# A language-model tower on one core: reciprocal roots with one Newton step and one third-order step, and beta added to the residual before the normed rows come

**Profiler page.** One profiled execution on the slowest core, in us unless ns is written; L12 is line 12 of the kernel. 1 busy time (PEld: TensorE's weight loads), 2 busy tenths in 40 slices (PEclk: granted clock), 3 DMA queues, 4 the chain that ended last, 5 costly groups with the idle time before them and its releaser, 6 DMA issues.

```text
span 1514.5 us, 25806 instructions
## 1 busy us (share of the span) xinstructions
PE 1405.1 (93%) x7898; PEld 953.4 (63%) x7899; DVE 766.8 (51%) x2481; ACT 645.6 (43%) x1286; POOL 466.4 (31%) x505
## 2 busy tenths in 40 slices
PE   7999998999999999999978999998999999799994
PEld 6788887666676676676635555554555555466663
DVE  5466676500000000010467788887879787555443
ACT  1343433312212211212365665646575656454553
POOL 5436623220000000003156242433433121116555
PEclk9999999999999999999999999999999999999997
DMA  6401101434323423423011310101012013215331
GB/s 227 110 15 50 34 29 34 156 110 137 123 87 119 141 87 110 150 87 101 15 57 32 122 44 29 43 29 44 29 43 71 1 43 112 78 58 170 93 88 39
DMA packets 74288, 119.04 MB, mean 79 GB/s; under 512 B 10114, under 2 KB 56945, under 8 KB 73042
## 3 DMA queue, kind: packets, MB, share of 16 engines
q1 hardware_dynamic: 58754, 81.14, 16.9%
q0 software_dynamic: 15440, 36.73, 7.3%
HBM read 81.91 MB, written 41.07 MB: 81 GB/s over the span
## 4 chain that ended last, share of the span: by engine, by line
PE 73%; DVE 11%; issue 7%; ACT 5%; POOL 2%; DMA 1%; DVEq 0%; POOLq 0%; ACTq 0%; SPq 0%
PE banks L1601 15%; PE banks L1590 14%; PE banks L1389 5%; PE banks L1678 4%; PE banks L516 4%; PE banks L1692 4%; PE banks L1448 4%; PE banks L1424 4%; PE banks L1401 3%; PE banks L533 2%; PE banks L574 2%; PE banks L584 2%; PE banks L542 2%; PE banks L1457 1%; PE banks L1490 1%
## 5 line engine op out<-in xcount | busy, mean ns | idle before, releaser
L1601 PE MATMUL banks<-lin_w_area,all_big 128*128 128x256 f32 x1024 | 225.7, 381 | 2.4 <-ACT all_big L1894 1.9
L1590 PE MATMUL banks<-lin_xT_area,lin_w_area 128*128 128x512 f32 x512 | 223.6, 593 | 2.4 <-ACT lin_xT_area L1903 1.4
L1894 ACT ACTIVATE all_big<-banks,all_b1T 128x512 f32<-128x512 f32 x128 | 87.8, 687 | 320.0 <-PE banks L1590 320.0
L1601 PEld LDWEIGHTS banks<-lin_w_area,all_big 128*128 128x128 f32 x1024 | 193.2, 190 | 32.6 <-issue 5.6
L1590 PEld LDWEIGHTS banks<-lin_xT_area,lin_w_area 128*128 128x128 f32 x512 | 96.8, 190 | 117.4 <-issue 92.7
L1755 ACT ACTIVATE lin_w_area<-banks,all_f_shift,all_f_scale 128x512 f32<-128x512 f32 x128 | 99.8, 779 | 142.8 <-PE banks L1389 141.4
L2300 DVE TENSOR_TENSOR lin_y_area<-banks,lin_b_area 128x256 f32<-128x256 f32 x64 | 27.2, 425 | 194.7 <-PE banks L1601 194.7
L1317 POOL DMA_DIRECT2D out_moe<-lin_y_area x16 | 12.3, 768 | 367.3 <-issue 367.3
L1401 PEld LDWEIGHTS banks<-lin_w_area 64*128 64x128 f32 x512 | 41.2, 187 | 130.5 <-issue 104.0
L1401 PE MATMUL banks<-lin_w_area 64*128 64x256 f32 x512 | 92.4, 432 | 32.3 <-DVE lin_x_area L2060 32.1
L2053 DVE TENSOR_TENSOR lin_w_area<-lin_w_area 128x512 f32<-128x512 f32 x128 | 113.3, 885 | 10.1 <-ACT lin_w_area L1757 6.4
(11 more groups left out here) (331 smaller groups left out, 2555.7 us busy)
## 6 DMA issues: line engine op xcount, KB each, us to landing
lin_w_area<-in_L_ffn_W_dram SPq DMA_DIRECT2D x32, 1024.0 KB, 7.9
rows_moe<-lin_w_area SPq DMA_DIRECT2D x8, 1024.0 KB, 12.6
lin_x_area<-rows_moe SPq DMA_DIRECT2D x16, 512.0 KB, 9.3
out_moe<-lin_y_area POOLq DMA_DIRECT2D x16, 512.0 KB, 9.0
lin_xn<-rows_moe SPq DMA_DIRECT2D x39, 128.0 KB, 2.1
all_big<-in_L_ffn_expert_w_dram SPq DMA_DIRECT2D x8, 512.0 KB, 7.6
lin_y_area<-all_h SPq DMA_DIRECT2D x8, 512.0 KB, 3.8
lin_late_area<-in_L_ffn_expert_w_dram SPq DMA_DIRECT2D x8, 512.0 KB, 6.2
```

What stands on the lines that cost most here:

```text
L1590: ins = pe.matmul(H_BANKS[n % 2], W1[q][:, k, n * P:(n + 1) * P], mxT[q][:, k, :], start=k == 0, stop=k == DC - 1)
L1601: ins = pe.matmul(Y_BANKS[t % 2][:, 0:D], hT[q][:, k, t * P:(t + 1) * P], W2[q][:, k, :], start=k == 0, stop=k == HC - 1)
L1894: act.activation(hT[q][:, n, :], H_BANKS[n % 2], ACT.Gelu, bias=c.b1T[:, bass.ds(e * HC + n, 1)])\
```

**Timings so far.**

| what | us |
|---|---|
| time, median of 3 runs | 1514.41 (1512.95 to 1519.16) |
| profiled execution: its own time | 1516.45 |
| profiled execution: span | 1514.5 |
| PE busy | 1405.1 (93%) |
| DVE busy | 766.8 (51%) |
| ACT busy | 645.6 (43%) |
| POOL busy | 466.4 (31%) |
| chain that ended last: PE, DVE, issue, ACT | 73%, 11%, 7%, 5% |
| PE idle before L1401, put down to DVE's mask L2060 | 32.1 |
| PE's mean granted clock | 0.981 of full speed |

**Task.**

```python
def _layernorm(x, axis=-1, eps=1e-05):
    m = jnp.mean(x, axis=axis, keepdims=True)
    v = jnp.var(x, axis=axis, keepdims=True)
    return (x - m) / jnp.sqrt(v + eps)
...
# linear attention: the features of q and k need every head's length
nrm = jnp.linalg.norm(z, axis=-1, keepdims=True)
zn = z / jnp.maximum(nrm, 1e-12)
...
# second mixture of experts, top 1, with a norm at its end
he = jax.nn.gelu(jnp.einsum('end,edh->enh', xe, expert_w1), approximate=False)
ye = jnp.einsum('enh,ehd->end', he, expert_w2)
out = jnp.einsum('end,ne->nd', ye, onehot) * top_val[:, None]
mu = jnp.mean(out, axis=-1, keepdims=True)
var = jnp.mean((out - mu) ** 2, axis=-1, keepdims=True)
out = (out - mu) * jax.lax.rsqrt(var + LN_EPS) * ln_gamma + ln_beta
...
h = _L0_tok_ref(x, ...)
h = h + _L0_attn_ref(_layernorm(h), ...)
h = h + _L0_ffn_ref(_layernorm(h), ...)
h = h + _L1_attn_ref(_layernorm(h), ...)
h = h + _L1_ffn_ref(_layernorm(h), ...)
```

**Modification.** A new function `rsqrt_end` takes a third-order step (4 operations). Every reciprocal root is now the guess, one Newton step and this step, 9 operations where there were 11; the number under the root is scaled by 64/9 in an operation that was there already. Of the lengths, the first part (unit 7) keeps its operations and the second (unit 8) has 4 where it had 6. In `finish`, POOL adds beta to the residual rows in place as soon as these are loaded (a new wait on `rest_loaded`), and then adds that sum to the scaled rows when they come; before it added the residual to the scaled rows and then beta.

```diff
--- before.py
+++ after.py
@@ -62,9 +62,9 @@
 LN_EPS = 1e-5
 ATT_SCALE = 1.0 / D ** 0.5
 EMB_SCALE = float(D) ** 0.5
-RSQRT_MAGIC = 0x5F3759DF
+RSQRT_MAGIC, RSQRT_SCALE = 0x5F3759DF, 64.0 / 9.0
 EXP_LO, EXP_HI = 2.061153622438558e-09, 485165195.4097903
-FRONT_STEPS, LINEAR_STEPS, POST_STEPS = 82, 158, 21
+FRONT_STEPS, LINEAR_STEPS, POST_STEPS = 78, 146, 19
 
 
 def turn(j, p):
@@ -120,11 +120,20 @@
     step.run(dve.scalar_tensor_tensor(out, tmp, 1.5, out, ALU.add, ALU.mult))
 
 
+def rsqrt_end(dve, step, out, val, tmp):
+
+
+    step.run(dve.tensor_tensor(tmp, out, out, ALU.mult))
+    step.run(dve.tensor_tensor(tmp, tmp, val, ALU.mult))
+    step.run(dve.scalar_tensor_tensor(tmp, tmp, -10.0 / 3.0, tmp, ALU.add, ALU.mult))
+    step.run(dve.scalar_tensor_tensor(out, tmp, 5.0, out, ALU.add, ALU.mult))
+
+
 def rsqrt(dve, step, out, val, tmp):
 
     rsqrt_guess(dve, step, out, val)
-    for _ in range(3):
-        rsqrt_refine(dve, step, out, val, tmp)
+    rsqrt_refine(dve, step, out, val, tmp)
+    rsqrt_end(dve, step, out, val, tmp)
 
 
 def scope(nc, ctx, prefix):
@@ -290,7 +299,7 @@
     for n in range(PT):
         step(dve.bn_aggr(w.mv[:, n, :], w.stats[:, n, :]))
     step.wait()
-    step.run(dve.tensor_scalar(w.var[:], w.mv[:, :, 1], LN_EPS, None, ALU.add))
+    step.run(dve.tensor_scalar(w.var[:], w.mv[:, :, 1], LN_EPS, RSQRT_SCALE, ALU.add, ALU.mult))
     rsqrt(dve, step, w.rstd[:], w.var[:], w.tmp[:])
     if before_out is not None:
         before_out()
@@ -847,12 +856,12 @@
         clip, root, tmp, big = feature_tmp
         for src, scale, dst in ((c.nodes, 2.0, c.f_scale), (c.qw, 1.0, c.f_weight)):
             step.run(dve.tensor_scalar(clip[:], src[:], 0.0, scale, ALU.max, ALU.mult))
-            step.run(dve.tensor_scalar(big[:], clip[:], 1e-30, None, ALU.max))
+            step.run(dve.tensor_scalar(big[:], clip[:], 1e-30, RSQRT_SCALE, ALU.max, ALU.mult))
             rsqrt(dve, step, root[:], big[:], tmp[:])
             step.run(dve.tensor_tensor(root[:], root[:], clip[:], ALU.mult))
             if dst is c.f_weight:
                 step.run(dve.tensor_copy(clip[:], root[:]))
-                step.run(dve.tensor_scalar(big[:], clip[:], 1e-30, None, ALU.max))
+                step.run(dve.tensor_scalar(big[:], clip[:], 1e-30, RSQRT_SCALE, ALU.max, ALU.mult))
                 rsqrt(dve, step, root[:], big[:], tmp[:])
                 step.run(dve.tensor_tensor(root[:], root[:], clip[:], ALU.mult))
             f = 1.0 if dst is c.f_scale else 1.0 / FEAT ** 0.5
@@ -1349,13 +1358,15 @@
         pair(PAIRS - 3, True, True, True, True, False)
         pair(PAIRS - 2, True, True, True, False, False)
         pair(PAIRS - 1, True, True, False, False, False)
-        def finish(f, r):
+        def finish(f, r, i):
+            wait_apart(pool, c.passed, rest_loaded[r], (i + 1) * (16 * UN))
             for q in q3:
-                wait_apart(pool, c.passed, r1["scaled"], done(f, q))
-                pool.tensor_tensor(o[q], o[q], rest[r][:, q, 0:D], ALU.add).then_inc(r1["rest_added"], 1)
+                pool.tensor_tensor(rest[r][:, q, 0:D], rest[r][:, q, 0:D], c.beta[:], ALU.add)\
+                    .then_inc(r1["rest_added"], 1)
             for q in q3:
                 wait_apart(pool, c.passed, r1["rest_added"], done(f, q))
-                pool.tensor_tensor(o[q], o[q], c.beta[:], ALU.add).then_inc(r1["summed"], 1)
+                wait_apart(pool, c.passed, r1["scaled"], done(f, q))
+                pool.tensor_tensor(o[q], o[q], rest[r][:, q, 0:D], ALU.add).then_inc(r1["summed"], 1)
             for q in q3:
                 wait_apart(pool, c.passed, r1["summed"], done(f, q))
                 pool.indirect_dma_start(
@@ -1366,15 +1377,15 @@
         pool.wait_ge(s["bout_added"], PAIRS)
         send(PAIRS - 2)
         count_sent(PAIRS - 2)
-        finish(0, 0)
+        finish(0, 0, 0)
         send(PAIRS - 1)
-        finish(1, 1)
+        finish(1, 1, 0)
         count_sent(PAIRS - 1)
         for f in range(2, EARLY):
-            finish(f, f % 2)
+            finish(f, f % 2, f // 2)
         with pool.Fori(0, (FLIGHTS - EARLY) // 2) as i:
             for r in (1, 0):
-                finish(i * 2 + EARLY + 1 - r, r)
+                finish(i * 2 + EARLY + 1 - r, r, i + EARLY // 2 + 1 - r)
 
     def tensor(pe, end_front):
 
@@ -2084,7 +2095,7 @@
             for n in range(PT):
                 step(dve.bn_aggr(norm.mv[:, n, :], norm.stats[:, n, :]))
             step.wait()
-            step.run(dve.tensor_scalar(norm.var[:], norm.mv[:, :, 1], LN_EPS, None, ALU.add))
+            step.run(dve.tensor_scalar(norm.var[:], norm.mv[:, :, 1], LN_EPS, RSQRT_SCALE, ALU.add, ALU.mult))
 
         def summed(j):
             wait_apart(dve, c.passed, s["h_summed"], j + 1)
@@ -2122,12 +2133,11 @@
 
             if part == 0:
                 dve.wait_ge(s["sq_read"], turn(j, 1))
-                step.run(dve.tensor_scalar(ss[:], ss[:], 1e-24, None, ALU.max))
+                step.run(dve.tensor_scalar(ss[:], ss[:], 1e-24, RSQRT_SCALE, ALU.max, ALU.mult))
                 rsqrt_guess(dve, step, rn[:], ss[:])
                 rsqrt_refine(dve, step, rn[:], ss[:], rtmp[:])
             else:
-                rsqrt_refine(dve, step, rn[:], ss[:], rtmp[:])
-                rsqrt_refine(dve, step, rn[:], ss[:], rtmp[:])
+                rsqrt_end(dve, step, rn[:], ss[:], rtmp[:])
                 dve.sem_inc(s["length_known"], 1)
 
 
@@ -2223,7 +2233,7 @@
             post_step.wait()
             post_step.run(dve.tensor_tensor(var1[:], mv1[:, :, 1], tv1, ALU.mult))
             post_step.run(dve.tensor_tensor(var1[:], var1[:], tv1, ALU.mult))
-            post_step.run(dve.tensor_scalar(var1[:], var1[:], LN_EPS, None, ALU.add))
+            post_step.run(dve.tensor_scalar(var1[:], var1[:], LN_EPS, RSQRT_SCALE, ALU.add, ALU.mult))
             rsqrt(dve, post_step, root1[:], var1[:], tmp1[:])
             if not first(f):
                 wait_apart(dve, c.passed, r1["normed"], f * UN)
```

**Effect.** Change in run time: -0.76%.

The kernel takes 1504.7 us (median; 1502.81 to 1508.63) where the kernel before, timed beside it, takes 1515.01 us: a ratio of 0.9924, 95% interval 0.9909 to 0.9938. The profiled execution took 1504.3 us, with a span of 1502.7 us, 11.8 us under the span of before.

The account below looks back on a forecast made before the run. PE, busy for 93% of the span, was taken as the bound, so savings count only where the chain of waits runs on DVE. Pairs 7, edges 2 and end 2.5 summed to 11.5 us: 1503 us, between 1499 and 1509.

Parts of the forecast that it names:

- A pair: Linear attention, units 8 to 13: shorter lengths and norms save 1.37 us at most, counted 1.0; 7 us for 7 pairs.
- other releasers: Linear attention: ACT and the collision of POOL's unit vectors with DVE take some of each pair's 1.37 us, leaving 1.0.
- The end: After the last scaled row: beta additions moved ahead (2.08 us) and the shorter root (0.4 us) save about 2.5 us.
- a risk: Beta's additions slow DVE beside them, within the rival of 1513 to 1516 us; within 0.5% had 0.19, slower 0.02.
- The edges: Front's first and last roots, linear attention's start, last pair's second norm: 0.4 to 0.65 us each, together about 2 us.
- the flights: PE or ACT sets the pace there, as in the front's middle pairs and first mixture; no gain expected.

**Why the prediction was right, and where its terms were off.**

**The main cause.** In the linear attention each pair of sequences needs three reciprocal roots on VectorE, one of the vectors' lengths and two of norms. They lie in a stretch in which VectorE works almost without a gap (busy 16.35 of the 18 us from 1022 to 1040 us, before) and TensorE waits for the masks that VectorE makes behind them. Two operations fewer for each root let the masks come earlier: TensorE's wait for masks fell from 32.1 to 22.5 us, 9.6 us, most of the 11.8 us by which the profiled execution became shorter. The new roots without the new order of GpSimd's additions had 22.0 us of these waits, the new order without the new roots had 31.9. In time, the new roots alone gave 0.9947 of before (0.9925 to 0.9969), the new order alone 1.0001 (0.9985 to 1.0017), both together 0.9924 (0.9909 to 0.9938); the first and the last interval overlap, so the times alone don't show what the order adds to the roots.

**A pair was forecast at 1.0 us; it is 1.29 us.** From one output projection to the next, four pairs took 279.62 us before and 274.45 after. The forecast listed 1.37 us (0.65 for the lengths, 0.4 and 0.32 for the norms) and took about a quarter off for other releasers; almost none of that was lost. With the lengths alone a pair gained 0.49 us, with the norms alone 0.78, with all new roots 1.29: each root returns what its own part of VectorE's order loses, and the parts add up. GpSimd's long multiplication behind the lengths (4.0 us for the pair of unit vectors; VectorE's product beside it takes 2.30 us where most take 0.69) moved with the lengths and kept its cost.

**The end was forecast at 2.5 us; it is 0.5 us.** This is the step that failed. The end is the time from ScalarE's last copy out of TensorE's banks (its last eviction) to the first send of the last rows. The sum took the three additions of beta out of the end (2.08 us) and two operations of the last root (0.4 us), and checked only that GpSimd had time for the additions earlier; that they might slow VectorE beside them it named as a risk, without a price. GpSimd had the time; but it makes the additions while VectorE is at the last flight's root, and three operations of that root took 0.60, 1.23 and 0.62 us instead of 0.17, 0.17 and 0.16. So 1.95 of the 2.08 us came back on another engine. With the new order alone, the time from the last eviction to the first send went from 10.54 to 10.45 us. With the last flight's additions moved to where GpSimd stood idle before the scaled rows of the flight ahead, the three operations took 0.17, 0.24 and 0.16 us and the end 8.28 us: the forecast gain was there, but not at the place that the change chose.

The page "SBUF — State Buffer" of the Trainium skill, section "Who interferes with whom", describes such a collision: a VectorE instruction with two inputs in SBUF, beside a GpSimd instruction that reads SBUF, or one in a two-port mode, shares a port pair with GpSimd, and the one that comes later waits for whole instructions of the other. The trace agrees for two of the three stretched operations: the second (one input) ended 0.05 us after the second of GpSimd's additions, at 1487.86 and 1487.81 us, and the third (two inputs) 0.03 us after the third, at 1488.52 and 1488.49. The first (one input) does not fit by the recorded times, which are rough for GpSimd: it began 0.49 us ahead of the first addition, beside the last send of the flight ahead, and ended 0.11 us into that addition. That the additions are behind its delay as well is shown by moving them away, for beside the sends no operation of that root then took over 0.24 us; how they act ahead of their recorded start is open. Whether the operations with one input ran in a two-port mode no trace shows.

**The edges were forecast at 2 us; only part of that can be shown.** The first mixture began 2.66 us earlier, more than the two roots of 0.4 us that lie alone on the front's path. The root of the first norm shows its part exactly: TensorE's wait for that norm is 3.09 to 3.10 us in the four profiles with the old front and 2.70 us in the three with the new one, 0.4 us as forecast. Most of the rest is not the change's: two experiments that kept the front of before began the mixture at 272.80 and 273.54 us, as early as the changed kernels (272.31 to 273.08), while before itself and a third with the old front had 275.64 and 276.20. In those two, TensorE's granted clock from 40 to 53 us was 0.83 and 0.81, in the five others 0.92 to 0.97. The 1.38 us gained in the pair at the turn of the loop are not shown to be the change's either, for that pair took 71.43 to 75.73 us in seven profiles with no relation to it. In the other direction, the first twelve matrix multiplications of the last stage took 8.39 us where they took 7.11 (and 6.87 to 7.11 in all the experiments); the granted clock over the first 9 us of that stage was 0.66 against 0.81 (0.81 to 0.84 in the experiments). So two microseconds too few for the pairs met two too many for the end, scatter of one to two came with either sign, and a sum of 11.5 us for a measured 11.5 us (0.76% of 1515; the medians lie 10.3 us apart) is partly luck.

**In the flights, where nothing was expected, the roots gave nothing and the additions cost nothing.** TensorE sets the pace there. Busy times from 1400 to 1480 us, before and then after (PE, PEld, DVE, ACT, POOL):

```profile
1400.00:1480.00 80.00, 80.00 (x352) 56.15 (x351) 36.92 (x155) 43.29 (x98) 45.81 (x56) 1.00 0.31 91
```

```profile
1400.00:1480.00 80.00, 80.00 (x348) 55.72 (x347) 46.76 (x153) 42.84 (x97) 44.71 (x56) 1.00 0.30 85
```

VectorE is busy 9.84 us longer there: its operations on 128x3 numbers, stretched beside GpSimd's additions, take 27.4 us where they took 16.7. TensorE still works through all 80 us, and each of the last six flights begins 12.52 us after the one before it, in both profiles. The stretching is why VectorE's busy time did not fall although it has 112 operations fewer (765.9 us against 766.8). With the new roots alone it fell to 748.9 us; with the new order alone it rose to 786.7.

**What to carry to other kernels.**

Count a saved operation only where the engine's work runs without a gap and another engine waits at its end; there, in this kernel, small savings on separate stretches added up almost in full. When work is moved off the end to "idle" time of an engine, look at what the other engines do at that very time, not only whether the engine itself has room: the GpSimd additions beside VectorE's short chain cost 1.95 of the 2.08 us that moving them was to save. A busy total that stays the same can hide two changes of opposite sign, so read it by stages.

**What the runs showed of the hardware that was not expected.**

- VectorE operations on 128x3 numbers, 0.16 to 0.17 us by themselves, took up to 1.23 us beside GpSimd additions of 128x256 numbers (0.67 us each), and the total delay (1.95 us) was nearly the whole of GpSimd's 2.01 us, though the first 0.43 us of it lay ahead of the additions' recorded start.
- TensorE's granted clock in the front (40 to 53 us) was 0.81 or 0.83 in two profiles and 0.92 to 0.97 in five, so part of that stretch ran at the lower of its two levels (1.2 of 2.4 GHz), more of it in the first two; TensorE had waited 2.7 to 3.1 us for the first norm just before it. What decided between the two is open. In the first 9 us of the last stage the clock was 0.66 after the change and 0.81 to 0.84 in the six other profiles, again part of the stretch at the lower level, and the twelve matrix multiplications there took 8.39 us against 6.87 to 7.11.
- The pair at the turn of the loop took 71.43 to 75.73 us in seven profiles, with no relation to the change, where the four other periods compared here repeated within 0.03 us between kernels with the same roots in this stage.
